# Cross-attention and a routed expert layer: the head's work in another order

## What was changed

The instructions are the same but for one more table load by hand and eight fewer warming matmuls; their order on the engines is another, a transfer goes to another queue, and waits stand elsewhere. VectorE's order for the whole head is written anew behind the function definitions.

```diff
-WARM = 20
+WARM = 12
@@ SyncE
             for b in range(B):
+                if b == 2:
+                    sp.dma_start(cb[:], const_b).then_inc(cb_in, 16)
                 sp.dma_start(x[:, 2 * b:2 * b + 2, :],
...
@@ GpSimd
-            for b in range(B):
-                first_std(b)
+            first_std(0)
+            first_std(1)
+            split_low_up(0)
+            first_std(2)
+            first_std(3)
+            pool.wait_ge(q_done, TH)
+            pool.wait_ge(k_done, TH)
+            pool.memset(weigh_t, 1.0).then_inc(ones_set, 1)
+            second_std(0)
+            second_std(1)
             pool.wait_ge(cb_in, 16)
             pool.wait_ge(small_hi, 2)
             (gate_lo, then the low part of btab: as before)
             pool.wait_ge(small_lo, 2)
-            split_low_up(0)
+            second_std(2)
             split_low_up(1)
-            pool.wait_ge(q_done, TH)
-            pool.wait_ge(k_done, TH)
-            pool.memset(weigh_t, 1.0).then_inc(ones_set, 1)
-            second_std(2)
+            second_std(3)
             split_low_up(2)
-            second_std(3)
@@ ScalarE
             act.dma_start(ca[:], const_a).then_inc(ca_in, 16)
-            act.dma_start(cb[:], const_b).then_inc(cb_in, 16)
+            act.wait_ge(consts, 1)
+            act.activation(primer[:], minus_half[:], ACT.Exp)
             act.wait_ge(ca_in, 16)
...
             copy_q(0)
+            softmax_exp(0)
+            copy_q(1)
             split_small()
-            copy_q(1)
-            softmax_exp(0)
             copy_xn(0)
+            split_up(0)
             softmax_exp(1)
+            copy_xn(1)
             copy_prob(0)
-            copy_xn(1)
             softmax_exp(2)
+            softmax_exp(3)
             copy_prob(1)
+            high_weights(0)
             copy_xn(2)
-            softmax_exp(3)
-            split_up(0)
+            high_weights(1)
             copy_prob(2)
             copy_xn(3)
+            act.activation(primer[:], minus_half[:], ACT.Silu)
+            copy_prob(3)
             split_up(1)
-            copy_prob(3)
             copy_xn2(0)
             copy_xn2(1)
-            split_up(2)
-            act.wait_ge(consts, 1)
-            act.activation(primer[:], minus_half[:], ACT.Silu)
             copy_logits(0)
+            copy_logits(1)
+            copy_flipped(0)
+            copy_xn2(2)
+            copy_flipped(1)
             gate_step(0, 0)
...
@@ VectorE, the order before
-            dve.wait_ge(cb_in, 16)
-            dve.wait_ge(warmed, 1)
-            dve.tensor_tensor(earlier, ...)
-            copy_k(0) copy_k(1) first_moments(0) first_moments(1) row_max(0) row_max(1)
-            first_norm(0) first_moments(2) divide(0) first_norm(1) first_moments(3) divide(1)
-            row_max(2) row_max(3) first_norm(2) residual(0) divide(2) first_norm(3) residual(1)
-            divide(3) second_norm(0) second_norm(1) low_part(0) low_part(1) residual(2)
-            residual(3) second_norm(2) step(0, 0) second_norm(3) low_part(2) choose(0)
-            low_part(3) choose(1) choose(2) step(1, 1) mark_chosen(0) mark_chosen(1)
-            mark_chosen(2) choose(3) mark_chosen(3) step(2, 0) place() locate() mark_blocks()
-            mark_rows(0) mark_rows(1) step(3, 1) mark_rows(2) mark_rows(3) steps()
-            fetch_table() steps_of() step(4, 0) shift_logits() owners() set_spread(0, 0)
-            set_spread(1, 1) low_weights(0) goal_table() step(5, 1) add_base(0) add_base(1)
-            low_weights(1) weights()
@@ VectorE, the order after
+            copy_k(0) first_moments(0) first_moments(1) row_max(0) copy_k(1) first_norm(0)
+            dve.wait_ge(warmed, 1)
+            dve.wait_ge(cb_in, 16)
+            dve.tensor_tensor(earlier, ...)
+            first_norm(1) divide(0) row_max(1) row_max(2) first_moments(2) first_moments(3)
+            row_max(3) divide(1) first_norm(2) first_norm(3) divide(2) residual(0) residual(1)
+            divide(3) second_norm(0) second_norm(1) residual(2) low_part(0) low_part(1)
+            second_norm(2) residual(3) choose(0) mark_chosen(0) low_part(2) second_norm(3)
+            choose(1) step(0, 0) low_part(3) mark_chosen(1) choose(2) choose(3)
+            mark_chosen(2) mark_chosen(3) step(1, 1) low_weights(0) place() step(2, 0)
+            locate() mark_rows(0) mark_rows(1) step(3, 1) mark_blocks() mark_rows(2)
+            mark_rows(3) steps() fetch_table() steps_of() step(4, 0) owners() set_spread(0, 0)
+            set_spread(1, 1) shift_logits() low_weights(1) step(5, 1) add_base(0) add_base(1)
+            goal_table() weights()
@@ TensorE
             for n in range(TH):
                 (K projection of half n)
-            for n in range(TH):
                 (Q projection of half n)
...
-            for b in range(B):
+            def energies(b):
...
-            pe.wait_ge(cb_in, 16)
...
             def gate(b):
+                if b == 0:
+                    pe.wait_ge(small_lo, 1)
...
-            pe.wait_ge(small_lo, 2)
-            pe.wait_ge(small_hi, 2)
+            energies(0)
+            energies(1)
+            pe.wait_ge(cb_in, 16)
             turn_xn(0)
+            energies(2)
+            turn_xn(1)
             turn_prob(0)
-            turn_xn(1)
+            energies(3)
             attend(0)
...
             attend(3)
             gate(0)
-            enter_h1(0)
             gate(1)
-            enter_h3(0)
             turn_xn2(2)
-            enter_h1(1)
             flip(0)
-            turn_xn2(3)
+            enter_h3(0)
             flip(1)
+            enter_h1(0)
             gate(2)
-            enter_h3(1)
-            flip(2)
+            turn_xn2(3)
+            enter_h1(1)
+            prefix(0)
+            flip(2)
             gate(3)
+            enter_h3(1)
+            flip(3)
+            leave(0)
             enter_h1(2)
-            flip(3)
+            prefix(1)
+            prefix(2)
+            prefix(3)
             enter_h3(2)
-            leave(0)
-            for b in range(B):
-                prefix(b)
             enter_h1(3)
             enter_h3(3)
             leave(1)
             enter_h1(4)
+            enter_h3(4)
             leave(2)
             (the four groups of find)
-            enter_h3(4)
             leave(3)
             spread_values()
             turn_goal()
             enter_h1(5)
-            pick_goal()
             enter_h3(5)
             leave(4)
+            pick_goal()
...
             pe.wait_ge(goal_ready, 1)
+            pe.wait_ge(small_lo, 2)
             turn_x(0, 0, 0)
```

More of the change, by code:

```diff
@@ L345, in _ @@
                                ALU.subtract).then_inc(small_lo, 1)
-            second_std(0)
-            second_std(1)
             pool.wait_ge(small_lo, 2)
-            split_low_up(0)
+            second_std(2)
             split_low_up(1)
-            pool.wait_ge(q_done, TH)
-            pool.wait_ge(k_done, TH)
-            pool.memset(weigh_t, 1.0).then_inc(ones_set, 1)
-            second_std(2)
+            second_std(3)
             split_low_up(2)
-            second_std(3)
             last_result = pool.to_reg(CH * P - 1)
@@ L464, in _ @@
             copy_q(0)
+            softmax_exp(0)
+            copy_q(1)
             split_small()
-            copy_q(1)
-            softmax_exp(0)
             copy_xn(0)
+            split_up(0)
             softmax_exp(1)
+            copy_xn(1)
             copy_prob(0)
-            copy_xn(1)
             softmax_exp(2)
+            softmax_exp(3)
             copy_prob(1)
+            high_weights(0)
             copy_xn(2)
-            softmax_exp(3)
-            split_up(0)
+            high_weights(1)
             copy_prob(2)
             copy_xn(3)
+            act.activation(primer[:], minus_half[:], ACT.Silu)
+            copy_prob(3)
             split_up(1)
-            copy_prob(3)
             copy_xn2(0)
             copy_xn2(1)
-            split_up(2)
-            act.wait_ge(consts, 1)
-            act.activation(primer[:], minus_half[:], ACT.Silu)
             copy_logits(0)
+            copy_logits(1)
+            copy_flipped(0)
+            copy_xn2(2)
+            copy_flipped(1)
             gate_step(0, 0)
[L488 to L492, removed]
             copy_xn2(3)
             copy_logits(2)
+            copy_flipped(2)
+            split_up(2)
             gate_step(1, 1)
-            copy_flipped(2)
             copy_logits(3)
+            copy_flipped(3)
             gate_step(2, 0)
-            copy_flipped(3)
-            high_weights(1)
             gate_step(3, 1)
@@ L596, in _ @@
             dve.wait_ge(ca_in, 16)
-            dve.wait_ge(cb_in, 16)
-            dve.wait_ge(warmed, 1)
-            dve.tensor_tensor(earlier, count(E, (P, E, E)), cb[:, COUNT:COUNT + E].unsqueeze(2).broadcast_to((P, E, E)),
-                              ALU.is_lt)
             def normalise(b, src, mom, inv, dst, ready, done):
```

(99 more changed lines are left out.)

## The computation

```python
q = ctx @ Wq.T + bq; k = ctx @ Wk.T + bk
a = softmax(q @ k.T)                                   # 256 x 256 in each of 4 batches
x = x + einsum('bln,bmn->blm', layernorm(x), a)
h = layernorm(x)                                       # 1024 tokens
scores = softmax(h @ gate_w.T)                         # 16 experts
idx = top_k(scores, 4); w = scores[idx]
y = sum over the 4 of w * ((silu(h @ w1.T + b1) * (h @ w3.T + b3)) @ w2.T + b2)
z = (silu(h @ sw1.T + sb1) * (h @ sw3.T + sb3)) @ sw2.T + sb2      # shared, inner size 352
x = x + y + z
```

## The kernel as it stood

| | |
|---|---|
| median of 3 executions | 221.21 us (221.05 to 223.56) |
| the profiled execution: its own time / its span | 218.68 / 216.9 us |
| mean granted TensorE clock | 0.959 |
| TensorE busy | 195.9 us (90%) |
| VectorE busy | 139.2 us (64%) |
| GpSimd busy | 93.9 us (43%) |
| ScalarE busy | 87.1 us (40%) |

### One profiled run, no edit

One profiled execution on the slowest core, in us unless ns is written; L12 is line 12 of the kernel. 1 busy time (PEld: TensorE's weight loads), 2 busy tenths in 40 slices (PEclk: granted clock), 3 DMA queues, 4 the chain that ended last, 5 costly groups with the idle time before them and its releaser, 6 DMA issues.

```text
span 216.9 us, 4160 instructions
## 1 busy us (share of the span) xinstructions
PE 195.9 (90%) x1085; PEld 166.0 (77%) x1085; DVE 139.2 (64%) x411; ACT 87.1 (40%) x231; POOL 93.9 (43%) x106
## 2 busy tenths in 40 slices
PE   8662996999999799999999999999999999996685
PEld 5151875777897587989999999989999999984553
DVE  0662698967999838887885555665555555440585
ACT  0340675542101446667664433343434343429100
POOL 0134036500005783777747777775344334442000
PEclk9996699999999969999999999999999999998599
DMA  6970002176841588889852434434422222012996
GB/s 209 379 290 0 0 5 97 48 182 133 186 85 48 187 262 251 247 274 288 257 203 92 126 126 146 135 132 142 133 94 90 91 91 70 30 36 76 361 349 221
DMA packets 21544, 33.46 MB, mean 154 GB/s; under 512 B 3248, under 2 KB 16568, under 8 KB 21435
## 3 DMA queue, kind: packets, MB, share of 16 engines
q1 hardware_dynamic: 17443, 23.86, 36.0%
q0 software_dynamic: 3792, 8.40, 11.9%
q10 hardware_dynamic: 288, 0.93, 1.1%
HBM read 20.72 MB, written 8.26 MB: 134 GB/s over the span
## 4 chain that ended last, share of the span: by engine, by line
PE 68%; DVE 12%; DMA 10%; SPq 2%; issue 2%; POOL 2%; ACT 1%; POOLq 0%; DVEq 0%; ACTq 0%
PE bank L1141 22%; PE bank L1162 18%; PE bank L1126 5%; PE bank L1151 5%; DMA arena<-results 4%; PE bank L972 4%; PE bank L1133 4%; DMA spare<-ctx_t 3%; PE bank L935 2%; PE bank L961 2%; PE bank L996 2%; PE bank L1203 2%; DMA xg<-blocks 1%; DVE blocks L604 1%; PE bank L1012 1%
## 5 line engine op out<-in xcount | busy, mean ns | idle before, releaser
L371 POOL DMA_INDIRECT results<-spare,goal_i x47 | 47.4, 1009 | 40.7 <-DVE spare L853 33.7
L1162 PE MATMUL bank<-arena,spare 88*128 x188 | 48.3, 380 | 0.0
L364 POOL DMA_INDIRECT blocks<-rows,fetch_i x32 | 32.8, 1025 | 33.8 <-DVE fetch_i L725 24.4
L1141 PE MATMUL bank<-split,xg_hi 128*128 x188 | 46.3, 328 | 1.2 <-DVE xg_lo L840 0.7
L1141 PEld LDWEIGHTS bank<-split,xg_hi 128*128 128x128 f32 x188 | 33.1, 191 | 1.9 <-issue 1.6
L1162 PEld LDWEIGHTS bank<-arena,spare 88*128 88x128 f32 x188 | 31.9, 190 | 2.7 <-issue 0.2
L835 DVE TENSOR_TENSOR spare<-bank,spare 128x176 f32<-128x176 f32 x47 | 16.0, 341 | 24.8 <-ACT spare L515 24.2
L1141 PE MATMUL bank<-split,xg_lo 128*128 x94 | 30.6, 325 | 0.0
L515 ACT ACTIVATE spare<-bank 128x176 f32<-128x176 f32 x47 | 14.9, 317 | 37.3 <-PE bank L1141 37.3
L510 ACT CAST xg_hi<-bank 128x256 fp32r<-128x256 f32 x47 | 17.5, 373 | 27.4 <-PE bank L1126 26.8
L853 DVE COPY spare<-bank 128x256 f32<-128x256 f32 x47 | 19.8, 422 | 13.4 <-PE bank L1162 13.4
(11 more groups left out here) (155 smaller groups left out, 279.8 us busy)
## 6 DMA issues: line engine op xcount, KB each, us to landing
xg<-blocks SPq DMA_DIRECT2D x47, 128.0 KB, 2.6
spare<-w_in SPq DMA_DIRECT2D x16, 352.0 KB, 4.4
arena<-results SPq DMA_DIRECT2D x8, 512.0 KB, 7.3
arena<-w_in SPq DMA_DIRECT2D x1, 2816.0 KB
spare<-wpack SPq DMA_DIRECT2D x3, 385.0 KB, 7.5
blocks<-xr SPq DMA_DIRECT2D x4, 256.0 KB, 6.5
rows<-blocks SPq DMA_DIRECT2D x4, 256.0 KB, 2.1
out_rows<-x SPq DMA_DIRECT2D x8, 128.0 KB, 4.1
```

Of the source, the lines that this page charges most:

```text
L364: pool.indirect_dma_start(out=blocks[:, t % BRING, :], out_offset=None, in_=rows[:, :], in_offset=bass.IndirectOffsetOnAxis(ap=fetch_i[:, ...
L371: pool.indirect_dma_start(out=results[:, :], out_offset=bass.IndirectOffsetOnAxis(ap=goal_i[:, j:j + 1], axis=0), in_=result[:, slot, :], ...
L1141: ins = pe.matmul(dst, a[:, par, half, :], split[:, bass.ds(e, 1), w, cols].rearrange("p a n -> p (a n)"), start=False, stop=half == KD - ...
L1162: ins = pe.matmul(dst, e_ht[:, par, half, :], w2[:, bass.ds(e, 1), half, :].rearrange("p a n -> p (a n)"), start=half == 0, stop=half == 1)
```

## A guess before measuring

The prediction took the head to be bound by order, not by any engine's work: 221.2 less 5.3 (stall) less 3.0 (earlier start) plus 0.3 (shorter warming, later constants) gives 213.2 us, range 209.5 to 217.0.

## Measured

Run time went down by 3.4%.

| | before | after |
|---|---|---|
| median of 10 executions each, us | 221.4 (218.74 to 225.81) | 213.73 (210.83 to 215.63) |
| ratio after / before | | 0.9664, 95% interval 0.9594 to 0.9733 |
| profiled execution: own time / span, us | 218.68 / 216.9 | 215.0 / 213.1 |
| mean granted clock | 0.959 | 0.976 |
| TensorE / VectorE busy, us | 195.9 / 139.2 | 195.5 / 138.8 |

The ratio leaves out, on either side, the executions over 1.5% above the fastest of their kernel. It says 3.4% off, 221.4 x 0.0336 = 7.4 us. The busy times hardly move: what went is waiting.

The account below looks back on a forecast made before the run.

Parts of the forecast that it names:

- The stall's term: Head, before TensorE's first transpose of the normalised x: the 5.3 us stall was on the path and goes.
- I keep 3 us: Head, first energies: starting near 7 to 8 us wins 3 to 4 us more, of which 3 are kept.
- only reordered: After the second normalisation: TensorE is full, its work keeps its amount, and the expert tiles start 8 us sooner.
- the routing part: Routing chain on VectorE: keeps its length (12.28 of 13.00 us busy), counts come ahead of one more shared-expert matmul group.
- The price of the shorter warming: Start of the kernel: 0.3 us added to the time for shorter warming and later constants together.

## Afterwards

### Why the prediction was right, and where its terms were off

**The main cause.** The first transpose of the normalised x waited for two small tables that it doesn't read. With that one wait moved, and nothing else of the change but GpSimd's own wait for its tables a little earlier, the kernel took 213.1 us where the kernel before took 219.58 us on the same chip, ratio 0.9694 (0.9654 to 0.9734); the whole change took 212.54 us there, 0.9693 (0.9644 to 0.9743), and 0.9664 (0.9594 to 0.9733) in its own comparison. All the rest of the change is worth 0.6 us by the medians (213.1 - 212.54), less than the intervals can tell from nothing.

**The time.** Forecast 213.2 us, measured 213.73 us. The forecast was 5.3 us for the stall, 3.0 us for an earlier start, 0.3 us back: 8.0 us in all. The ratio gives 7.4 us. The sum held by luck in part: two errors in it went opposite ways.

**The stall's term was too small.** It was put at its length, 5.3 us; the moved wait alone brought 6.7 us by its ratio (5.8 to 7.6). The missing part is, as far as the runs show, the clock. TensorE, idle from 14.87 us on, was granted 0.82 of its speed in the stall and 0.84 in the 15 us behind it, that is, it ran part of them at 1.2 in place of 2.4 GHz. With unused matmuls in the stall, and the stall left as it was, these read 1.00 and the kernel took 2.0 us less (ratio 0.991, 0.9876 to 0.9945). The Trainium skill, "TensorE: Matmul & The Clock Gate", section "HAM oscillation — how this bites in real kernels", tells of this: a wait long enough puts the engine back to the lower clock, and the work behind it starts slowly. The trace of the kernel before agrees, with 0.50 granted from 20 to 24 us, when the work had begun again. (A row of this kind gives the window and its length, the busy us and instructions of TensorE, its weight loads, VectorE, ScalarE and GpSimd, then the granted clock, the DMA share and GB/s.)

```profile
20.00:24.00 4.00, 3.04 (x13) 2.48 (x14) 1.11 (x4) 2.09 (x6) 0.09 (x1) 0.50 0.00 0
```

Not all of the 2.0 us comes on top of the 5.3 us, as the kernel with the wait moved has new waits: TensorE works for only 3.82 us of the stall's 5.30 us.

**The step that failed: "I keep 3 us".** The prediction let the energies start earlier, kept 3 us of that on top of the stall, and carried them unshortened to the expert tiles, TensorE being full on the way and its work "only reordered". Energies started at 10.82 us in the first trace of the changed kernel and at 8.04 us in the second, the forecast being 7 to 8 us; the early start is real in the second. What failed is that it counts for 3 us once the stall is gone: beside the moved wait alone, the whole change measured 0.6 us. The early table load and the projections in turn did pay, 1.8 us (ratio 0.992, 0.9876 to 0.9964), while the stall was still there, because the release of the stall hung on the energies through VectorE.

The traces show the gain arrive at the end of the front and then shrink. The second norms of the first two batches (VectorE L604) end at 29.58 us with the wait moved alone and at 25.85 us in the changed kernel's second trace, 3.7 us sooner. From the start of these norms to the tiles' first product this kernel takes 44.59 us (68.45 - 23.86; in its first trace 44.72 us), and with the old order put back from the gate on 42.96 us (68.96 - 26.00), at a granted clock of 1.00 in all three. The rows of the second trace of the changed kernel, then of the one with the old order put back:

```profile
23.86 1.99 DVE L604 TENSOR_SCALAR blocks<-x,mv,rstd 128x256 f32<-128x256 f32 x4
```

```profile
26.00 1.99 DVE L604 TENSOR_SCALAR blocks<-x,mv,rstd 128x256 f32<-128x256 f32 x4
...
68.96 0.59 PE L1146 MATMUL bank<-split,xg_hi 128*128 x2 [0.59 <-DVE xg_lo L783]
```

So 1.6 us go in the new later order. TensorE, taken as full from 53 to 66 us, is busy for 11.74 of the 13.00 us in the changed kernel and for all 13.00 us with the old order put back. What it waits for in the changed kernel is a small table of VectorE, and this wait is absent with the old order:

```profile
PE bank L1065 <- DVE spread_v L742: 1.3, 1, 1.3
```

The tiles begin at 73.28 us with the moved wait alone and at 68.45 us with the whole change. Most of these 4.8 us does not belong to the kernels. First, each trace has a stretch at the lower clock about here, ahead of the tiles in the one and in the first tiles in the other. With the wait moved alone:

```profile
61.00:63.00 2.00, 2.00 (x7) 1.57 (x6) 1.83 (x13) 0.00 (x0) 0.43 (x1) 0.57 0.00 0
63.00:65.00 2.00, 2.00 (x7) 1.59 (x7) 1.71 (x8) 0.00 (x0) 1.70 (x2) 0.58 0.20 61
```

and in the changed kernel's second trace:

```profile
68.45:70.00 1.55, 1.55 (x6) 1.55 (x7) 0.10 (x1) 0.95 (x1) 0.96 (x2) 0.56 0.79 174
70.00:72.00 2.00, 2.00 (x7) 1.65 (x6) 0.85 (x2) 0.98 (x2) 1.70 (x2) 0.50 0.86 288
```

By the chain of waits 1.6 us of the 4.8 us are gone where the results' last read-back begins (196.43 - 73.28 = 123.15 us for 193.23 - 68.45 = 124.78 us), which is what the slow rows at the first tiles cost by my estimate, 1.7 us (0.44 of 1.55 and 0.50 of 2.00). Second, the trace with the wait moved has one more such stretch, with TensorE busy all the time:

```profile
30.00:35.00 5.00, 5.00 (x21) 3.80 (x20) 4.02 (x12) 2.95 (x5) 1.53 (x3) 0.66 0.16 52
```

By my estimate it costs 1.7 us (0.34 of 5.00). The mean granted clock of this execution is 0.966 and that of the kernel's four others 0.976, so they probably ran without it. Third, 0.9 us go in the read-back. Its piece of the chain with the wait moved alone, and then in the changed kernel's second trace:

```profile
196.43 8.58 DMA arena<-results
```

```profile
193.23 9.48 DMA arena<-results
```

It took from 8.62 to 9.86 us in the four traces of the changed kernel and its two near copies (20 warming matmuls, the old later order), so this difference can be that of two executions. What is left, 4.8 - 1.6 - 1.7 - 0.9, is 0.6 us, as the medians show; two of the terms are estimates, so the agreement is rough.

**The later order.** The prediction gave the routing part no gain of its own. In the times that is right: with the old order put back from the gate on, the kernel took 212.48 us beside 212.54 us. In the traces the new order is even 1.6 us longer up to the tiles, as said; the trace with the old order had a start 2.1 us later (10.18 for 8.04 us), and four executions of each kernel don't tell 1.6 us from nothing. The traces also show how a gain is given back there: the counts come 7.0 us sooner than before (46.1 for 53.1 us), the row indices for the gathers only 4.4 us (61.07 for 65.48 us). Between the counts and the search that VectorE waits for stand seven matmul groups of the shared expert in the new order and five in the old one. VectorE's wait for the search is 1.75 us in the row:

```profile
60.63 0.19 DVE L706 CAST pair_i<-bank 128x32 int32<-128x32 f32 x1 [1.75 <-PE bank L1045]
```

That these 2.6 us (7.0 - 4.4) would be won by an order in between was not tried.

**The price of the shorter warming.** 0.3 us had been set for it and the later constants. With 20 warming matmuls put back the changed kernel took 212.48 us, the same as the 212.54 us with 12.

**VectorE and GpSimd.** One thing the change does well shows in the rows and not in the time. The second norms of the first two batches, before, with the moved wait alone, and in the changed kernel (a row each, of three traces):

```profile
31.98 3.12 DVE L604 TENSOR_SCALAR blocks<-x,mv,rstd 128x256 f32<-128x256 f32 x4
```

```profile
25.58 4.00 DVE L604 TENSOR_SCALAR blocks<-x,mv,rstd 128x256 f32<-128x256 f32 x4
```

```profile
26.64 1.99 DVE L604 TENSOR_SCALAR blocks<-x,mv,rstd 128x256 f32<-128x256 f32 x4
```

The same four operations take 1.99 to 4.00 us. In the first two GpSimd is subtracting low parts of the up weights at that time, in the third only two smaller tables:

```profile
26.00 2.54 POOL L334 TENSOR_TENSOR split<-spare,split 128x512 fp32r<-128x512 f32 x2
```

```profile
27.05 0.42 POOL L351 TENSOR_TENSOR gate_lo<-cb,gate_hi 128x32 fp32r<-128x32 f32 x1
27.55 0.93 POOL L354 TENSOR_TENSOR btab<-cb,btab 32x352 fp32r<-32x352 f32 x1
```

The Trainium skill, "SBUF — State Buffer", section "Who interferes with whom", says that a `tensor_scalar` can take the port pair that VectorE shares with GpSimd, and that one then blocks the other. These rows agree with it: the norms took 1.99 us in all four traces of the new order of the front and 3.12 or 4.00 us in the four of the old one. No run changed GpSimd's work alone, so the cause is argued and not shown; and 3.12 and 4.00 us stand beside the same subtraction. TensorE waited 2.6 us for these norms with the wait moved alone, and 0.6 us at most in the changed kernel; in the kernels' times no more than the 0.6 us is seen of it.

### What to carry to other kernels

Look at an idle engine's releaser and ask whether the instruction reads what it waits for; a wait written for a later instruction is the cheapest thing to move, and here it was all that could be measured of a gain that came with a rewrite of four engines' orders. Price such a stall by its length and by the granted clock of the rows behind it. What is won ahead of a stall can pay as long as the stall's release hangs on it and be worth nothing once the stall is gone, so the terms of such a change don't add up. Before two traces are compared, see by the mean clock and the time of the other executions whether each is a usual one of its kernel, and on which side of the row compared a slow stretch lies.

### What was not expected of the hardware

The same program ran its projections at 593 ns a record in one execution and at 1061 ns in another, and its first energies started at 8.04 and 10.82 us. The granted clock read 1.00 in that stretch in both, so this column didn't show it, and the durations did. The first trace, then the second:

```profile
4.60:10.40 5.80, 5.79 (x8) 2.45 (x9) 2.54 (x9) 0.69 (x1) 1.55 (x4) 1.00 1.05 380
```

```profile
4.60:10.40 5.80, 5.33 (x16) 2.86 (x16) 3.96 (x12) 1.26 (x4) 1.87 (x4) 1.00 1.05 368
```

What TensorE had done before was the same, 12 warming matmuls of 2.74 us in all. The Trainium skill, "TensorE: Matmul & The Clock Gate", section "What's actually happening", says that one kernel shows a different number of slow matmuls at its start from run to run; the two traces agree.

In every trace here there is a stretch of lower clock near the start of the expert tiles or some us ahead of it, as 0.81 from 66 to 75 us in the changed kernel. What sets its place was not found, and by the estimate above it moves the rows behind it by about 1.7 us.
